# Two chained attention layers: the sum of a group's scaled exponent sums moves from VectorE to GpSimd

## The diff under test

GpSimd now sums the nine scaled sums of each tile, in place, in four additions (widths 4, 2, 1, and the ninth column into `tile_sum`), each of which waits for the one before. VectorE's sum is dropped, and its inverse moves from after chunk 1 to after chunk 2. The last group (a single tile) keeps its own path on VectorE.

```diff
             def inverse(i):
-                n = len(GROUPS[i])
-                dve.wait_ge(m_scaled, i + 1)
-                nc.vector.tensor_reduce(tile_sum[:, i % 2, 0:n], scaled[:, i % 2, 0:n, :], AX.X, ALU.add).then_inc(m_sum, 1)
                 invert(i)
...
-                if t and j == 1 and n == 0:
+                if t and j == 2 and n == 0:
                     inverse(GROUP_OF[t] - 1)
...
-                nc.gpsimd.tensor_tensor(scaled[:, s, 0:n, :], factor[:, s, 0:n, :], ssum[:, s, 0:n, :], ALU.mult)\
+                sums = scaled[:, s, 0:n, :]
+                nc.gpsimd.tensor_tensor(sums, factor[:, s, 0:n, :], ssum[:, s, 0:n, :], ALU.mult)\
                     .then_inc(m_scaled, 1)
+                pool.wait_ge(m_scaled, i + 1)
+                for k, width in enumerate((4, 2, 1)):
+                    if k:
+                        pool.wait_ge(m_halved, 3 * i + k)
+                    nc.gpsimd.tensor_tensor(sums[:, :, 0:width], sums[:, :, 0:width], sums[:, :, width:2 * width], ALU.add)\
+                        .then_inc(m_halved, 1)
+                pool.wait_ge(m_halved, 3 * (i + 1))
+                if i >= 2:
+                    pool.wait_ge(m_inv, i - 1)
+                nc.gpsimd.tensor_tensor(tile_sum[:, s, 0:n], sums[:, :, 0], sums[:, :, NJ - 1], ALU.add).then_inc(m_sum, 1)
```

More of the change, by code:

```diff
@@ L229, in attention_kernel @@
         m_min, m_diff, m_exp, m_scaled = (sem(n) for n in ("m_min", "m_diff", "m_exp", "m_scaled"))
-        m_sum, m_inv, m_weight, vw_done = (sem(n) for n in ("m_sum", "m_inv", "m_weight", "vw_done"))
+        m_halved, m_sum, m_inv, m_weight, vw_done = (sem(n) for n in ("m_halved", "m_sum", "m_inv", "m_weight", "vw_done"))
         extra_kept, fill_mm, flush_mm, flush_added, own_added = (sem(n) for n in ("extra_kept", "fill_mm", "flush_mm", "flush_added", "own_added"))
```

## The program it belongs to

```python
# x: (2, 64, 96, 96), so N = 9216 positions of 64 channels
# layer 0: inner width 32, softmax over the second index
scores = einsum('bcn,bcm->bnm', theta, phi)
x1 = Wo @ einsum('bnm,bcm->bcn', softmax(scores, -1), g) + bo + x
# layer 1: q, k have 8 rows, v has 64; softmax over the QUERIES (axis -2)
attn = softmax(einsum('bnd,bdm->bnm', q, k), axis=-2)      # 9216 x 9216
out = einsum('bcm,bnm->bcn', v, attn) + x1
```

## Where the time went without the edit

| | |
|---|---|
| time, median of 3 runs | 1878.68 us (1875.28 to 1930.41) |
| the profiled execution, its own time | 1886.76 us |
| its span on the slowest core | 1885.0 us (other cores from 1870.9) |
| busy: TensorE / VectorE / ScalarE / GpSimd | 93% / 96% / 92% / 20% |
| busy in 1400 to 1500 us (last stage): TensorE / VectorE / ScalarE / GpSimd | 84.40 / 98.36 / 96.78 / 10.57 us |

### One profiled run, no edit

The page is one execution under the profiler, slowest core; times in us unless marked ns, Lnnn a source line. Parts: engine busy times, 40 slices in busy tenths (PEclk is TensorE's granted clock), DMA queues, the critical chain, the costliest instruction groups (busy, mean ns, idle before and its releaser), DMA issues.

```text
span 1885.0 us, 26021 instructions; the slowest of 8 cores (1870.9 to 1885.0 us)
## 1 busy us (share of the span) xinstructions
PE 1752.3 (93%) x9314; PEld 890.5 (47%) x9314; DVE 1813.1 (96%) x1946; ACT 1736.6 (92%) x2410; POOL 376.7 (20%) x485
## 2 busy tenths in 40 slices
PE   9999999999999999999999988788888888888888
PEld 6777666664444444444444443333333333333333
DVE  6899999999999999999999989999999999999998
ACT  7888888889999999999999969999999999999997
POOL 3373221002222222222222220000010000000010
PEclk8888999999999999999999989999999999999999
DMA  5000000003444244442444430000000000000000
GB/s 112 1 1 1 1 1 2 1 1 63 71 69 69 54 67 70 68 71 54 67 71 66 78 67 0 1 1 1 1 1 1 0 1 1 1 0 1 1 0 14
DMA packets 43914, 54.20 MB, mean 29 GB/s; under 512 B 4024, under 2 KB 41672, under 8 KB 43720
## 3 DMA queue, kind: packets, MB, share of 16 engines
q0 software_dynamic: 29328, 40.71, 13.1%
q1 hardware_dynamic: 14456, 11.83, 2.9%
HBM read 2.90 MB, written 0.59 MB: 2 GB/s over the span
## 4 chain that ended last, share of the span: by engine, by line
PE 54%; ACT 27%; DVE 10%; issue 9%; POOL 0%; ACTq 0%; DVEq 0%; POOLq 0%
ACT ps L821 18%; PE ps L454 18%; PE ps L523 15%; PE ps L532 13%; DVE negm L912 5%; ACT p_third L821 4%; DVE psum_p L899 3%; PE ps L621 2%; ACT p_late L821 2%; PE ps L499 2%; ACT p_early L821 1%; PE ps L643 1%; DVE absd L868 1%; ACT p L760 1%; PE ps L665 1%
## 5 line engine op out<-in xcount | busy, mean ns | idle before, releaser
L912 DVE TENSOR_REDUCE negm<-ps 128x1 f32<-128x1024 f32 x648 | 740.4, 1217 | 15.0 <-PE ps L621 14.4
L621 PE MATMUL ps<-qs,th 128*128 128x512 f32 x1296 | 480.2, 453 | 117.7 <-ACT ps L821 66.1
L821 ACT ACTIVATE ps<-ps,negm 128x1024 f32<-128x1024 f32 x432 | 471.4, 1091 | 4.5 <-DVE negm L912 4.2
L899 DVE TENSOR_TENSOR psum_p<-p,psum_p 128x1536 f32<-128x1536 f32 (+1 forms) x288 | 434.4, 1576 | 3.1 <-ACT p L760 3.1
L760 ACT ACTIVATE p<-ps 128x1024 f32<-128x1024 f32 x432 | 411.5, 1028 | 23.6 <-PE ps L523 21.4
L868 DVE CUSTOM_DVE_ANT_1 absd<-ps,absd 128x920 f32<-128x920 f32 (+1 forms) x360 | 380.2, 1115 | 27.7 <-PE ps L454 25.5
L454 PE MATMUL ps<-psd,th 128*128 128x460 f32 (+3 forms) x1440 | 387.2, 413 | 2.6 <-DVE part L868 1.7
L621 PEld LDWEIGHTS ps<-qs,th 128*128 128x128 f32 x1296 | 196.7, 191 | 383.1 <-ACT ps L821 228.6
L523 PE MATMUL ps<-th,ph 98*128 98x512 f32 x1296 | 361.0, 413 | 2.1 <-DVE part L868 1.4
L708 ACT ACTIVATE absd<-ps 128x920 f32<-128x920 f32 (+1 forms) x360 | 328.7, 941 | 28.9 <-PE ps L454 14.6
L454 PEld LDWEIGHTS ps<-psd,th 128*128 128x128 f32 (+1 forms) x1440 | 258.6, 199 | 126.0 <-DVE part L868 61.3
(11 more groups left out here) (103 smaller groups left out, 916.4 us busy)
## 6 DMA issues: line engine op xcount, KB each, us to landing
q<-p POOLq DMA_DIRECT2D x138, 192.0 KB, 3.0
q<-p_more POOLq DMA_DIRECT2D x69, 192.0 KB, 3.0
x_sb<-x SPq DMA_DIRECT2D x9, 256.0 KB, 6.7
qs<-warm SPq DMA_DIRECT2D x12, 144.0 KB, 2.6
th<-warm SPq DMA_DIRECT2D x1, 1152.0 KB, 14.8
psd<-warm SPq DMA_DIRECT2D x1, 1152.0 KB, 19.9
qs<-warm SPq DMA_DIRECT2D x1, 1152.0 KB, 8.7
qs<-qk SPq DMA_DIRECT2D x6, 192.0 KB, 3.0
```

Of the source, the lines that this page charges most:

```text
L621: mm = nc.tensor.matmul(buffer(r)[:, c, :], th[:, t * 128:(t + 1) * 128], qs[:, at:at + BANK], start=True, stop=True)
L821: nc.scalar.activation(to, scores, ACT.Exp, bias=negm[:, s, n, j:j + 1], accum_out=ssum[:, s, n, j:j + 1]).then_inc(t_exp, 1)
L899: nc.vector.tensor_tensor(total, mine, total, ALU.add).then_inc(p_summed, 1)
L912: nc.vector.tensor_reduce(negm[:, s, n, j:j + 1], buffer(r).rearrange("p a n -> p (a n)"), AX.X, ALU.max, negate=True).then_inc(t_max, 1)
```

## Forecast, written ahead of the run

The prediction took the last stage as lockstep of TensorE, VectorE and ScalarE, with VectorE setting the pace at group boundaries. A gain of 0.1 to 0.2 us at each of 21 boundaries, taken as 3 us, gave 1875.7 us, 8 times in 10 between 1870 and 1881.

## Measured

New time over old: 0.9981, so close to no change.

| | before | after |
|---|---|---|
| median of 16 runs each | 1878.57 us | 1873.33 us |
| ratio after to before | | 0.9981, 95% interval 0.9974 to 0.9989 |
| span of the profiled execution, slowest core | 1885.0 us | 1873.3 us |
| period of a four-tile group, median over the 8 cores | 42.09 us | 41.98 us |

What follows compares the result with a forecast made beforehand.

Steps and rivals of the forecast that it cites:

- nothing lost at the boundary is won back inside the group: Last stage: three engines in lockstep, about 1.13 us a chunk, have little room, so a boundary's loss isn't recovered.
- 0.1 to 0.2 us at each of 21 boundaries: Group boundaries of the last stage: what remains of the gain, 2 to 4 us in all, taken as 3.
- ScalarE's idle 0.19 us: At a group's boundary ScalarE waits 0.19 us for the maximum of chunk 2; the change was to close this gap.
- cost chunk 3 about what it had cost chunk 2: VectorE's inverse, moved after chunk 2, still costs chunk 3 about its former cost, partly hidden by ScalarE's own pace.
- The weights of v come 1.03 us later than before, as forecast: GpSimd's weighting starts some 1 us later than at 1412.76, ends near 1415.2, still before the fill at 1416.60.
- The way to a slower time that the forecast named: GpSimd's additions cost several times 0.3 us; VectorE stands about 1 us at the inverse or the fill waits: 1899 us.

## Review

### Why the prediction was right

**The main cause.** A chunk is 1,024 queries of a tile, a boundary the place where one group of tiles ends and the next begins. VectorE's sum stood between the maxima of the first chunks behind a boundary, and the pace of all three engines hung on those maxima: before, the scores of chunk 2 were there at 1412.06, but VectorE began their maximum only at 1412.31, behind the sum and the inverse. Without the sum the exponent of chunk 2 starts 1.22 us after that of chunk 1 instead of 1.39. With the sum on GpSimd and the inverse left where it was, after chunk 1, the four-tile group took 41.92 us instead of 42.09, so the sum alone was worth 0.17 us; with the inverse moved as well, which is the change, it took 41.98. With the sum put back on VectorE next to the moved inverse, and GpSimd's additions gone, the group took 42.21 us and the kernel 1.0004 (0.9995 to 1.0013) of the time before; the change itself took 0.9981 (0.9974 to 0.9989). The forecast also held that nothing lost at the boundary is won back inside the group, and so it was: with the sum put back, chunk 3 started 0.23 us later behind chunk 2 than in the changed kernel, and the group took 0.23 us longer.

**The size.** The forecast was 0.1 to 0.2 us at each of 21 boundaries, 2 to 4 us, taken as 3; measured are 0.11 us at a settled four-tile boundary and about 3.5 us of time, with 2.1 to 4.9 as the interval. The periods carry 2.4 us of it: from the first to the last group's end, a core's mean went from 753.5 to 751.1 us. Of these, 14 settled four-tile periods, of 0.11 us each, and the small groups at the end (0.12 and 0.03) give 1.7; the rest lies in the first four periods, whose sum differs from core to core by 3.6 us before and 2.6 after, so it can't be put down to the change. Cores with the same mean granted clock can be compared directly, over 23 runs of the kernel before and 16 of the one after: at 0.994 the median span went from 1871.75 us (62 cores) to 1868.95 (68), at 0.997 from 1869.1 (4) to 1866.3 (25), by 2.8 us both times. What the time moved beyond that fits a difference of the clock: 36 of 128 cores had a mean of 0.996 or more after, 4 of 184 before. Whether the change brings that about isn't shown, and no step of the forecast contains it; that 3 came so near to 3.5 is in part luck. The forecast time, 1875.7 us, stands 2.4 us above the measured median of 1873.33, mainly because it started from the median of three runs, 1878.68 us, some 2 us above what the ratio compares.

**VectorE's inverse one chunk later.** The forecast let chunk 2's maximum come earlier by the sum's 0.21 us and by the inverse's 0.1 to 0.2 as well. That step was wrong, without harm to the total, because the forecast took no more than ScalarE's idle 0.19 us as the gain. The end of the maximum moved from 3.79 us behind the start of chunk 0's (1412.31 and the 1.21 us that one lasts, less 1409.73) to 3.60, by 0.19 alone, because chunk 2's scores end only then: TensorE writes them behind a fill (the product with the weighted v of an older tile), up to 1401.09, and the maximum follows at once. The inverse was also forecast to cost chunk 3 about what it had cost chunk 2. Without the sum it had a free place ahead of chunk 2, and it was moved to one that costs 0.06 us: back after chunk 1, with the sum still on GpSimd, it made the period 41.92 us and left chunk 2's start unchanged, 1.22 us after chunk 1's. So the later inverse isn't part of the gain; it gives back about a third of what the sum's removal brought (0.17 to 0.11). The times of the two, 0.9978 and 0.9981, don't separate them.

**GpSimd's additions.** They were put at about 0.3 us each with the hand-over, and the sum at some 1.5 us ahead of the inverse. The first three took 0.86 us from start to the fourth's start, 0.29 each, and the sum stood 1.6 us ahead. The weights of v come 1.03 us later than before, as forecast, and end 1.2 us before the fill. Four additions more left the period at 41.98 us. The way to a slower time that the forecast named, VectorE standing at the inverse for a late sum, is real and lies further on: with eight additions more VectorE stood 17.8 us at 21 inverses, and the kernel took 1893.27 us.

The Trainium skill ("VectorE: DVE Perf Modes", section on the TRN2 errata) puts the measured fixed part of a VectorE instruction at about 150 cycles at 0.96 GHz; from that figure an estimate is some 0.16 us however narrow the operand. The trace agrees within 0.02 us: 36 columns in the sum and 4 in the inverse took 0.18 us alike.

### What to carry to other kernels

Where three engines run in lockstep, price a small operation by its place and not by its length: the same inverse cost nothing while the next chunk's scores were still being written, 0.06 us one chunk later. Ahead of moving work, look in the timeline for what the next large instruction on the engine is really waiting for; if its input comes late anyway, that gap is where small work belongs. And a chain of small dependent operations can go to an idle engine as long as it ends before its result is asked for: here there were 1.6 us, room for five and a half steps of 0.29; four steps more cost nothing, eight more cost 0.82 us a four-tile group.

### What the runs showed of the hardware

During the first groups of the last stage the granted TensorE clock fell below the full one, how often and where differing between executions and cores. Windows of core 2, before and then after (us, busy time of TensorE, weight loads, VectorE, ScalarE and GpSimd, granted clock, DMA share, GB/s):

```profile
1130.00:1180.00 50.00, 39.42 (x130) 16.07 (x130) 48.76 (x46) 48.51 (x86) 3.07 (x8) 0.93 0.00 0
1180.00:1230.00 50.00, 39.84 (x174) 17.19 (x176) 48.96 (x50) 48.18 (x88) 4.70 (x11) 1.00 0.00 0
```

```profile
1130.00:1180.00 50.00, 39.52 (x132) 16.12 (x130) 48.64 (x45) 48.52 (x86) 3.86 (x12) 0.93 0.00 0
1180.00:1230.00 50.00, 40.73 (x169) 17.64 (x168) 47.80 (x46) 47.37 (x86) 4.97 (x13) 0.93 0.00 0
```

A mean of 0.93 mixes stretches at 2.4 and at 1.2 GHz. In windows of 4 us, after, core 2 had a granted clock of 0.99 or 1.00 from 1156 to 1192 us, 0.50 (1.2 GHz) from 1192 to 1196 and 0.65 from 1196 to 1200, then 1.00 again; before, it was at 1.00 throughout that stretch. TensorE's busy time doesn't tell the two apart: in the 20 us ahead of 1192 it was 13.0 us after and 12.7 before. What set off the fall isn't shown.

In the execution after, core 2's second four-tile period, which holds that fall, took 43.90 us; of the other cores, four took 41.86 or 41.87, one 42.87 and two 43.73. With the slowest of eight cores as the time, 2 us are more than half of what the change gains, and that is why differences of a tenth of a per cent are better read from settled periods than from times.
